# Layer 3's adjacency product from fp16 high and low parts, its rows split on GpSimd

### What does this kernel compute?

```python
h = jnp.maximum(_layernorm(x, axis=-1), 0.0)
x = x + _L0_gnn_ref(h, adj, L0_gnn_Wq, L0_gnn_Wk, L0_gnn_Wv)
h = jnp.maximum(_layernorm(x, axis=-1), 0.0)
x = x + _L1_gnn_ref(h, adj, ...)          # 8-head attention, masked by adj
h = jnp.maximum(_layernorm(x, axis=-1), 0.0)
x = x + _L2_gnn_ref(h, L2_gnn_W, L2_gnn_a, L2_gnn_beta, adj)
h = jnp.maximum(_layernorm(x, axis=-1), 0.0)
x = x + _L3_gnn_ref(h, adj, adj, L3_gnn_b)

def _L3_gnn_ref(x, W1, W2, b):            # W1 = W2 = adj
    A = jnp.einsum('od,bdn->bon', W1, x)
    C = jnp.einsum('od,bdn->bon', W2, x) + b[None, :, None]
    pre = A[:, :, None, :] + (C - A)[:, :, :, None]
    return jnp.max(jax.nn.relu(pre), axis=-1)
```

### Which lines change?

The adjacency's transpose is kept as an fp16 high part and the remainder as a low part. For each half of a group GpSimd casts the normalised rows of layer 3 to fp16 and subtracts the cast from the rows, which gives the low part. The product is three fp16 matmuls in place of one fp32 matmul. TensorE waits for the parts, and ScalarE, before it overwrites the rows, waits for the parts of the group before. The two new steps stand at the end of GpSimd's iteration. The constants that count the set-up grow by one.

```diff
-        adj_T = sb("adj_T", [P, P])
+        adj_T = pair("adj_T", [P, P])
...
-        h_part = [pair(f"h{n}_part", [P, GB * D]) for n in range(3)]
+        h_part = [pair(f"h{n}_part", [P, GB * D]) for n in range(4)]
...
+        h3_parts_ready = counter("h3_parts_ready", 4)
...
             def layer3(g, half):
-                pe.wait_ge(h_ready[3].sem, h_ready[3].at(g, 2 * half + 2))
+                pe.wait_ge(h3_parts_ready.sem, h3_parts_ready.at(g, 2 * half + 2))
                 fill(R2, g, 8 + half)
-                last = mm(R2.tensor[:], adj_T[:],
-                          h[3][:, 2 * half:2 * half + 2, :].rearrange("p b d -> p (b d)"), start=True, stop=True)
+                for n, (i, j) in enumerate(PASSES):
+                    last = mm(R2.tensor[:], adj_T[i][:], h_part[3][j][:, half * COLS:(half + 1) * COLS],
+                              start=(n == 0), stop=(n == len(PASSES) - 1))
                 last.then_inc(R2.filled.sem, 1)
...
             def norm3(g, _):
 
-                if counts(R2.filled.at(g, 0)):
-                    act.wait_ge(R2.filled.sem, R2.filled.at(g, 0))
+                if counts(h3_parts_ready.at(g, 0)):
+                    act.wait_ge(h3_parts_ready.sem, h3_parts_ready.at(g, 0))
                 normalise(3, g, x3[g.parity])
...
+            def split3(g, half):
+                pool.wait_ge(h_ready[3].sem, h_ready[3].at(g, 2 * half + 2))
+
+                if half == 0 and counts(R2.filled.at(g, 0)):
+                    pool.wait_ge(R2.filled.sem, R2.filled.at(g, 0))
+                rows_ = h[3][:, 2 * half:2 * half + 2, :].rearrange("p b d -> p (b d)")
+                columns = slice(half * COLS, (half + 1) * COLS)
+                p.tensor_copy(h_part[3][0][:, columns], rows_).then_inc(h3_parts_ready.sem, 1)
+                pool.wait_ge(h3_parts_ready.sem, h3_parts_ready.at(g, 2 * half + 1))
+                p.tensor_tensor(h_part[3][1][:, columns], rows_, h_part[3][0][:, columns], ALU.subtract)\
+                    .then_inc(h3_parts_ready.sem, 1)
...
                 normalise_probs(g2, 2)
+                split3(g4, 0)
+                split3(g4, 1)
```

More of the change, by code:

```diff
@@ L1125, in _ @@
             dve.wait_ge(const_pe, 3)
-            constant(v.tensor_copy(adj_T[:], R1[0].tensor[:, 0:P]))
+            constant(v.tensor_copy(adj_T[0][:], R1[0].tensor[:, 0:P]))
+            constant(v.tensor_tensor(adj_T[1][:], R1[0].tensor[:, 0:P], adj_T[0][:], ALU.subtract))
             dve.wait_ge(const_pe, 4)
@@ L1258, in norm0 @@
             @for_group
+            def split3(g, half):
[8 more added lines that the diff above has]
+                    .then_inc(h3_parts_ready.sem, 1)
+            @for_group
             def norm0(g, _):
@@ L1367, in iteration @@
                 normalise_probs(g2, 2)
+                split3(g4, 0)
+                split3(g4, 1)
             iterations(iteration)
-CONST_BV, CONST_WA, CONST_BIAS, CONST_TOTAL, CONST_SCALES, CONST_FIRST, CONST_DVE, CONST_POOL = C, 8, 10, 17, 24, 26, 42, 5
+CONST_BV, CONST_WA, CONST_BIAS, CONST_TOTAL, CONST_SCALES, CONST_FIRST, CONST_DVE, CONST_POOL = C, 8, 10, 18, 25, 27, 43, 5
 _INS = ["x", "adj", "L0_gnn_Wq", "L0_gnn_Wk", "L0_gnn_Wv", "L1_gnn_Wq", "L1_gnn_bq", "L1_gnn_Wk", "L1_gnn_bk",
```

### What did one profiled run look like?

The page is one execution under the profiler, slowest core; times in us unless marked ns, Lnnn a source line. Parts: engine busy times, 40 slices in busy tenths (PEclk is TensorE's granted clock), DMA queues, the critical chain, the costliest instruction groups (busy, mean ns, idle before and its releaser), DMA issues.

```text
span 1319.9 us, 33581 instructions
## 1 busy us (share of the span) xinstructions
PE 1173.3 (89%) x10261; PEld 842.5 (64%) x10261; DVE 1102.7 (84%) x4720; ACT 1110.5 (84%) x3673; POOL 980.7 (74%) x1259
## 2 busy tenths in 40 slices
PE   3589999999999999999999999999999999997653
PEld 1356766776677766776767766766667766765421
DVE  4347899999999999999999999999999999987742
ACT  3248999999999999999999999999999999988732
POOL 2357788888888888888888888888888888876521
PEclk7789999999999999999999999999999999999875
DMA  4145555566555655565555665566555565555210
GB/s 125 34 128 144 136 131 132 149 161 153 134 137 128 157 139 135 145 161 154 136 135 128 154 142 133 144 160 157 135 135 130 152 146 136 137 129 129 65 33 32
DMA packets 314211, 172.54 MB, mean 131 GB/s; under 512 B 213296, under 2 KB 297520, under 8 KB 314032
## 3 DMA queue, kind: packets, MB, share of 16 engines
q1 hardware_dynamic: 314032, 170.39, 51.8%
HBM read 69.67 MB, written 50.33 MB: 91 GB/s over the span
## 4 chain that ended last, share of the span: by engine, by line
PE 35%; ACT 34%; DVE 11%; issue 10%; POOL 7%; DMA 2%; SPq 1%; POOLq 0%; ACTq 0%; DVEq 0%
PE R L476 19%; ACT h L701 14%; ACT probs L773 9%; PE PT L559 4%; PE R L612 4%; PE O L476 3%; ACT att L808 3%; DVE att2b L1066 3%; ACT hp L689 2%; POOL rstd L1227 2%; POOL h_part_high L1241 2%; DVE attT_low L1030 2%; DMA hT_low<-h_part_low 1%; PE R L607 1%; ACT t_high L695 1%
## 5 line engine op out<-in xcount | busy, mean ns | idle before, releaser
L773 ACT ACTIVATE probs<-scores,negmax 128x128 f32<-128x128 f32 x1024 | 397.4, 397 | 47.3 <-DVE negmax L1011 47.3
L1313 POOL TENSOR_TENSOR probs<-probs,rsums 128x512 f32<-128x512 f32 x256 | 267.9, 1047 | 42.5 <-DVE rsums L1021 42.5
L701 ACT ACTIVATE h<-x,shift,rstd 128x256 f32<-128x256 f32 x512 | 265.0, 592 | 35.9 <-POOL shift L1229 35.9
L1011 DVE CUSTOM_DVE_ANT_0 scores<-S,mask 128x128 f32<-128x128 f32 x1024 | 234.4, 286 | 7.7 <-PE S L550 2.9
L1243 POOL TENSOR_TENSOR h_part_low<-h,h_part_high 128x1024 f16<-128x1024 f32 x96 | 205.0, 2135 | 5.4
L773 ACT ACTIVATION_READ_ACCUMULATOR probs<-scores,negmax 128x1 f32 x1024 | 201.3, 197 | 0.0
L925 DVE BATCH_NORM_STATS2 stats<-x 128x6 f32<-128x256 f32 x512 | 185.2, 415 | 9.5 <-DMA x<-in_x 5.1
L1241 POOL CAST h_part_high<-h 128x1024 f16<-128x1024 f32 x96 | 99.6, 1037 | 87.2 <-ACT h L701 87.2
L559 PE MATMUL PT<-ident,probs 128*128 128x128 f32 x1024 | 157.4, 276 | 6.1 <-POOL probs L1313 3.8
L559 PEld LDWEIGHTS PT<-ident,probs 128*128 128x128 f32 x1024 | 119.1, 143 | 24.7 <-issue 11.6
L1227 POOL TENSOR_TENSOR rstd<-veps,minus_half 128x4 f32<-128x4 f32 x128 | 129.6, 1012 | 0.0
(11 more groups left out here) (173 smaller groups left out, 3577.9 us busy)
## 6 DMA issues: line engine op xcount, KB each, us to landing
k_stack<-k_spill SPq DMA_DIRECT2D x192, 128.0 KB, 2.8
q_stack<-q_spill SPq DMA_DIRECT2D x192, 128.0 KB, 3.0
x<-in_x SPq DMA_DIRECT2D x32, 512.0 KB, 4.4
k_spill<-k SPq DMA_DIRECT2D x64, 256.0 KB, 3.2
q_spill<-q SPq DMA_DIRECT2D x64, 256.0 KB, 2.3
out<-x SPq DMA_DIRECT2D x32, 512.0 KB, 3.3
hT_high<-h_part_high SPq DMA_TRANSPOSE x96, 3.2
hT_low<-h_part_low SPq DMA_TRANSPOSE x96, 3.1
```

Of the source, the lines that this page charges most:

```text
L701: activation(h[n][:, b, :], x[:, b, :], ACT.Relu, bias=shift[n][:, b:b + 1], scale=rstd[n][:, b:b + 1]).then_inc(h_ready[n].sem, 1)
L773: last = activation(probs[:, u % 4, h, :], scores1[:, u % 2, h, :], ACT.Exp, scale=-1.0, bias=negmax[:, u, h:h + 1], accum_out=sums[:, u, ...
L1011: last = v.tensor_tensor_reduce(scores1[:, u % 2, h, :], S.tensor[:, h * N:(h + 1) * N], mask1[:], -1.0, BIG, ALU.add, ALU.min, negmax[:, ...
L1313: p.tensor_tensor(probs[:, u % 4, :, :], probs[:, u % 4, :, :], rsums[:, u, :].unsqueeze(2).to_broadcast([P, HQ, N]), ALU.mult)\
```

### How long did it take before?

| | before |
|---|---|
| time, median of 3 runs | 1325.47 us (1319.38 to 1328.51) |
| profiled execution: time, span | 1321.96 us, 1319.9 us |
| mean granted TensorE clock | 0.961 |
| TensorE busy | 1173.3 us (89%) |
| VectorE busy | 1102.7 us (84%) |
| ScalarE busy | 1110.5 us (84%) |
| GpSimd busy | 980.7 us (74%) |
| chain that ended last | PE 35%, ACT 34%, DVE 11%, issue 10%, POOL 7% |
| 300 to 1100 us: PE, DVE, ACT, POOL busy | 765.29, 734.50, 737.77, 659.49 of 800 us |

### What happened to the run time?

The edit cost 16.0% of the run time.

The changed kernel takes 1536.65 us (median of 4 runs; 1531.79 to 1540.12), the kernel before, measured beside it, 1324.66 us: 1.160 times as long (95% interval 1.157 to 1.162), 212 us more. The forecast was 1412 us, between 1390 and 1432: right in direction, far too small.

A forecast was written before the change was run, and what follows sets the result against it. The prediction took the ring of waits through ScalarE, GpSimd, VectorE and TensorE as the bound: 27 x 3.0 = 81 us, plus some 6 us in the last iterations, on 1325.5 gives 1412 us, between 1390 and 1432.

The forecast's parts named there:

- the delay: GpSimd's split puts layer 0's shift 3.35 us later; ScalarE's normalisation, slack 0.35 us, starts about 3.0 us later per group.
- TensorE's saving: Layer 3's product: three fp16 passes save about 0.42 us per group, 13.5 us over 32 groups, none counted, being off the chain.
- TensorE is also held at layer 3 until the split is done, to about 656.1, but no longer than ScalarE: At layer 3's product, TensorE waits for the split to about 656.1, no longer than ScalarE is held; nothing added.

### Why was the prediction wrong?

**Main cause.** The change cost 212 us. 115 us of them are the TensorE clock: once per group TensorE waits about 3.35 us for the low part of layer 3's rows, its granted clock falls to the lower level (0.50, 1.2 GHz), and some 10 us of its work behind the wait run at half speed, while VectorE and ScalarE wait for it. From 300 to 1100 us the mean granted clock was 1.00 before and 0.88 after. With 16 throwaway matmuls in front of the unchanged wait the clock stayed at 1.00 and the changed kernel took 1421.96 us, not 1536.65. The remaining 99 us against the kernel before (1322.93 us beside that run, 1324.66 beside the change) are the delay that GpSimd's split (the cast of the rows to fp16 and the subtraction that gives the low part) puts on the chain of waits between the engines.

**What was right, but for its size: the delay.** The prediction said that the split stands in GpSimd's list ahead of the shift for layer 0's normalisation, that this normalisation on ScalarE is a link of the chain with 0.35 us of slack, and that each group so loses about 3.0 us, 87 us in all. With the clock held at 1.00 the period, the time from one group to the next, grew from 37.04 to 40.37 us, 3.3 us, and the kernel lost 99 us; its chain runs over the split and the shift to that normalisation. The term was 0.3 us too small. A half's cast took 0.61 us and its subtraction 1.15 (0.53 and 1.08 had been taken as halves of the whole ones, and two of the forecast's halves of 1.7 us make 3.4 us, not 3.35), so that the shift came 3.57 us later, not 3.35.

**What was right: TensorE's saving is worth nothing.** Three fp16 passes at the full clock took 0.66 us in place of 0.86. With these passes and no split after the first group the steady period was 37.05 us, the same as before, and the kernel took 1331.98 us.

**The step that failed: "TensorE is also held at layer 3 until the split is done, to about 656.1, but no longer than ScalarE".** The wait itself was foreseen, with about the right length, and counted as harmless since it ran beside ScalarE's. But TensorE's idle time had a price of its own here: behind it the clock was at 0.50. The product that should have fallen from 0.86 to 0.65 us took 1.26 us, and, in the period of the product at 658.28 us, all the work up to 668 us was stretched: ScalarE waited 4.56 us for the transposed probabilities and 2.26 us for layer 2's product, where with the clock held it waited 2.50 us and not at all. The slow stretch replaced the shift as the last wait to end, and the period grew from 37.04 to 44.38 us, by 7.3 us where 3.0 were counted.

The page before held the warning. The row of the granted clock there begins with 7 7 8 and ends in 8 7 5, just where TensorE's busy digits are lower, and is 9 in between: the clock was lower where the engine was less busy. And the tail showed the price of the lower level. The fp32 matmuls of half a group in layer 3 lasted 1.02 us in the steady part (from 652.77 us on TensorE's timeline), but twice as long in the tail, behind an idle stretch of 6.75 us; the granted clock from 1272 to 1276 us was 0.50:

```profile
1273.56 2.07 PE L619 MATMUL R<-h,adj_T 128*128 128x512 f32 x2 [6.75 <-ACT h L701]
```

In the Trainium skill, "TensorE: Matmul & The Clock Gate", the section "What's actually happening" has it that "the default state is throttled, and activity releases the throttle". The trace after agrees: 0.50 behind the idle stretch, 1.00 again after some 10 us of busy TensorE. The section "HAM oscillation — how this bites in real kernels" of that page tells of a kernel in which a wait in every pass of a loop starts the next pass at the low clock, so that the price is paid each time. The trace of the changed kernel agrees here as well: the clock falls once in each of the 18 periods between 300 and 1100 us.

**The loss does not need the new product.** With the split left in and its parts unread, the product in fp32 as before, the kernel took 1461.09 us. TensorE was then held for 2.36 us by the probabilities, which GpSimd normalises after the split, and soon after for 0.82 us by ScalarE, and the clock fell behind these waits; its mean from 300 to 1100 us was 0.95. So GpSimd's added work in this place of its list is enough to starve TensorE, though nobody reads its result. Another place in the list was not tried.

**What stays open.** Which of the two holds, the shift on ScalarE or TensorE's wait for the parts, would set the 3.3 us if the other were gone was not tried. With the clock held at 1.00 the chain names the shift, but ScalarE had by then been held by TensorE's transposes, and waited only 0.61 us more for the shift. By an estimate from that one period, an earlier shift alone would win back 0.6 of the 3.3 us. Open is also why equal waits lower the clock in some periods and not in others: with the subtraction left out TensorE waited 2.11 to 2.13 us in each of 19 periods, and the clock fell in 12 of them. That kernel took 1422.75 us (one run).

### What carries over to other kernels?

When a change makes TensorE wait once per period in a kernel where it is otherwise busy, price the wait twice: the delay that it passes on, and the half-speed run that may stand behind it (here 3.3 us and 4.0 us per period). Look in the profile before for stretches with a lower granted clock; they show that the clock can fall and what the same instructions cost then. And an engine that is idle 18% of the time, as GpSimd was in the kernel before from 300 to 1100 us, is not free for 3.7 us more per period: what counts is which steps stand behind the new one in its list, and whether they have slack.

### What did the runs show of the hardware that was not expected?

- In the kernel with the cast alone (the subtraction left out) TensorE waited 2.11 to 2.13 us in each of 19 periods and was busy before and after. Behind 12 of these waits the clock fell, in the period shown more than a microsecond after work had resumed; behind the other 7 it stayed at 1.00, and the period was 38.8 us in place of 40.3 to 42.0. The waits of 3.34 to 3.37 us in the changed kernel lowered it each time. The wait of 0.82 us that the kernel before has in each period leaves it at 1.00.
- GpSimd's operations took more than half the time at half the size: 128x512 elements took 0.61 us for a cast and 1.15 us for a subtraction, 128x1024 took 1.04 and 2.13 us. Cutting the cast in two cost 0.18 us.
- 16 matmuls of 512 columns, 3.5 us per group of work that is thrown away, brought 115 us over the kernel: they ran where TensorE would have been idle, and the clock stayed at 1.00.
